# A register load moved in the attention, and a reordered gated collect with extra TensorE columns

## The edit

In the attention the second `READ` (lag 4) moves from behind `middles` and `low` to ahead of them. In both gated stages VectorE's steps are split finer and ordered so that a step and the one that needs its result are not neighbours; the collecting matmuls have lag 4 instead of 3 and come first in TensorE's turn, and the accumulation on VectorE lag 5 instead of 4. TensorE also runs two matmuls over 512 constant columns in each gated turn; nothing reads their result. The loads of the edge matrix in the first gated stage wait for the collecting matmuls, as those of the second did already. `lead` only lengthens the unrolled start of a walk.

```diff
--- before.py
+++ after.py
@@ -96,13 +96,13 @@
 READ = object()
 
 
-def walk(nc, eng, n, steps, blocks=None):
+def walk(nc, eng, n, steps, blocks=None, lead=0):
 
 
 
     depth = max(step[0] for step in steps)
     W = 2 * U if n % U == 0 and (n // U) % 2 else U
-    first = U if depth <= U else 2 * U
+    first = U if max(depth, lead) <= U else 2 * U
     assert depth <= first
     looped = first + (n - first) // W * W
 
@@ -644,14 +644,11 @@
                     sp.dma_start(hs4u[:, s % 4, :], hot_na[bass.ds(k * P, P), :]).then_inc(ht_loaded[s % 4], 16)
                 return step
 
-            def load_edge_hots(hot, hs_no, picked=None):
+            def load_edge_hots(hot, hs_no):
 
 
                 def step(k, s):
-                    if picked is None:
-                        hold(sp, "sp", (sc_done, hs_no * NS + k - 3))
-                    elif not (isinstance(k, int) and k < 4):
-                        hold(sp, "sp", (ht_used, picked * NS + k + 1))
+                    hold(sp, "sp", (sc_done, hs_no * NS + k - 3))
                     sp.dma_start(he4[:, s % 4, :], hot[bass.ds(k * P, P), :]).then_inc(he_loaded[s % 4], 16)
                 return step
 
@@ -673,7 +670,7 @@
                 sp.wait_ge(he_stored[s], NS // 4 * 16)
                 sp.wait_ge(ht_stored[s], NS // 4 * 16)
             spread(HM_G1, row_b)
-            walk(nc, sp, NS, [(0, load_node_hots(KB_G1 + 1)), (0, load_edges(G1_0, WK, gt["msg"], 0)), (2, load_edge_hots(hot_ea, 0, KB_G1 + 1))])
+            walk(nc, sp, NS, [(0, load_node_hots(KB_G1 + 1)), (0, load_edges(G1_0, WK, gt["msg"], 0)), (2, load_edge_hots(hot_ea, 0))], lead=2 * U)
             sp.wait_ge(gt["msg"], NS)
 
             def layer(l):
@@ -1377,15 +1374,19 @@
 
                 walk(nc, pe, NS, [(2, turn_s), (3, pick_max), (2, spread_s), add_up(l + 1, l + 1, ps_att, parts, 5), (1, mask_s), (0, pick_query)])
 
+            def stream(k, s):
+                for _ in range(2):
+                    pe.matmul(psv[:, 0, :], identb[:, :], all_ones, start=True, stop=True)
+
             def summed(hs_no, hl):
                 walk(nc, pe, NS, [add_up(hs_no, hl, ps_sum, parts_conv, 0)])
 
             def gated(c):
                 if c == 0:
-                    steps = [(0, pick_src(HT_G1, 0, G, 4, gt["prod"], 0)), add_up(0, 0, ps_sum, parts, 3)]
+                    steps = [add_up(0, 0, ps_sum, parts, 4), (0, pick_src(HT_G1, 0, G, 4, gt["prod"], 0)), (0, stream)]
                 else:
-                    steps = [(0, pick_src(HT_G2, 1 + L, G, 4, gt["prod"], NS)), add_up(HS_G2, HL_G2, ps_sum, parts, 3)]
-                walk(nc, pe, NS, steps)
+                    steps = [add_up(HS_G2, HL_G2, ps_sum, parts, 4), (0, pick_src(HT_G2, 1 + L, G, 4, gt["prod"], NS)), (0, stream)]
+                walk(nc, pe, NS, steps, lead=2 * U)
 
             project(z, G, adp[0][:, :], G, xt_0)
 
@@ -1847,14 +1848,20 @@
                 cut = (H, 0)[c]
                 base = c * NS
 
-                def logit(k, s):
-                    r, s4 = s % 2, s % 4
+                def product(k, s):
+                    r = s % 2
                     dve.wait_ge(ht_used, kbp_no * NS + k + 1)
                     dve.wait_ge(gathered[s % 8], chunks_landed(ga, k, s))
                     wait(dve, gt["red"], base + k - 1)
                     dve.tensor_tensor(prod2g[:, r], rows8g[:, s % 8, :, WK:WG], psv[:, 4 + r, 0:C8 * G].rearrange("p (j c) -> p j c", c=G), ALU.mult).then_inc(gt["prod"], 1)
+
+                def logit(k, s):
+                    r = s % 2
                     dve.wait_ge(gt["prod"], base + k + 1)
                     dve.tensor_reduce(lg[:, r * C8:(r + 1) * C8], prod2g[:, r], AX.X, ALU.add).then_inc(gt["red"], 1)
+
+                def cut_off(k, s):
+                    r, s4 = s % 2, s % 4
                     dve.wait_ge(gt["red"], base + k + 1)
                     dve.wait_ge(e_loaded[s4], landed((0, 1 + L)[c], k, s, 4))
                     wait(dve, gt["sum"], base + k - 1)
@@ -1872,7 +1879,7 @@
 
                 once, twice = lower(hs_no, weighed, messages)
 
-                steps = [(3, once), (4, READ), (3, twice), (4, add_up(hs_no), True), (0, logit), (1, message)]
+                steps = [(0, product), (3, twice), (0, logit), (5, READ), (2, once), (0, cut_off), (5, add_up(hs_no), True), (1, message)]
                 walk(nc, dve, NS, steps, (DVE_ENGINE, blk_a))
                 dve.wait_ge(acc_done, (hs_no + 1) * NS)
 
@@ -1928,7 +1935,7 @@
                     dve.scalar_tensor_tensor(o, o, cor[:, s % 4:s % 4 + 1], ps_att[0], ALU.mult, ALU.add).then_inc(acc_done, 1)
 
                 once, twice = lower(hs_no, weighed, there)
-                walk(nc, dve, NS, [(0, products), (1, READ), (1, peak), (0, reduced), (1, raised, True), (0, middles), (1, low), (4, READ),
+                walk(nc, dve, NS, [(0, products), (1, READ), (1, peak), (0, reduced), (1, raised, True), (4, READ), (0, middles), (1, low),
                                    (3, twice), (4, add_raised, True), (2, once), (1, shifted)], (DVE_ENGINE, blk_a))
                 dve.wait_ge(acc_done, (hs_no + 1) * NS)
 
```

## What the kernel has to compute

```python
# gated collect (blocks 0 and 2)
gate = silu(edge_attr @ F1W + F1b) @ F2W + F2b
gate = gate + (emb[z[src]] * (emb[z[dst]] @ adapt)).sum(-1, keepdims=True)
msg  = gate * h[dst] * (cw * mj)[:, None]
agg  = segment_sum(msg, src)
...
# attention (block 0, 4 layers)
score = (Q[src] * K[dst]).sum(-1) + 0.1 * (edge_attr * Q[src][:, :40]).sum(-1) + logm[dst]
es    = exp(min(score - segment_max(score, src)[src], 20))
aggi  = segment_sum((es / denom[src])[:, None] * (h[dst] @ Wm), src)
```

## The kernel as it stood

| what | value |
| --- | --- |
| device time, median of 3 | 13686.31 us |
| profiled execution, its time / span | 13701.32 / 13699.6 us |
| busy over the span | PE 79%, DVE 86%, ACT 56%, POOL 54% |
| DMA, mean | 202 GB/s |
| gated stage (3700 to 3800 us), of 100 us | PE 64.36, DVE 94.50, ACT 73.28 busy; granted clock 0.53; DMA share 1.04 |
| gated stage (12600 to 12700 us), of 100 us | PE 63.30, DVE 94.21, ACT 74.08 busy; granted clock 0.50; DMA share 1.02 |
| gated strips from 3520 to 3920 us | 144, 2.78 us each |
| attention with its table spreading (6000 to 6500 us), of 500 us | PE 437.25, DVE 445.68, ACT 339.54 busy; granted clock 0.96; DMA share 0.83 |

### Profiler output for the unedited kernel

The page is one execution under the profiler, slowest core; times in us unless marked ns, Lnnn a source line. Parts: engine busy times, 40 slices in busy tenths (PEclk is TensorE's granted clock), DMA queues, the critical chain, the costliest instruction groups (busy, mean ns, idle before and its releaser), DMA issues.

```text
span 13699.6 us, 632693 instructions
## 1 busy us (share of the span) xinstructions
PE 10854.4 (79%) x197699; PEld 8873.4 (65%) x198735; DVE 11844.5 (86%) x28565; ACT 7629.3 (56%) x27704; POOL 7404.3 (54%) x9217
## 2 busy tenths in 40 slices
PE   4799999667666988898888888798886677676577
PEld 3566666456666766686667766686665666676566
DVE  8688888688898899888998899889998889799997
ACT  0466666376676666666665666566664121167630
POOL 2577777464554655365553555365551545465445
PEclk5555555558656999899998999899996778685596
DMA  9433333666996888578884888488887857589867
GB/s 375 144 84 84 84 85 84 55 177 240 281 286 206 275 203 201 136 304 205 201 203 179 263 202 200 122 324 206 207 198 234 272 180 227 161 299 282 220 211 198
DMA packets 3519427, 2773.33 MB, mean 202 GB/s; under 512 B 2341177, under 2 KB 3123128, under 8 KB 3519018
## 3 DMA queue, kind: packets, MB, share of 16 engines
q1 hardware_dynamic: 2793946, 1087.59, 32.0%
q0 software_dynamic: 236192, 860.68, 22.3%
q10 hardware_dynamic: 489008, 821.78, 16.1%
HBM read 1656.63 MB, written 1112.41 MB: 202 GB/s over the span
## 4 chain that ended last, share of the span: by engine, by line
DVE 27%; PE 27%; issue 15%; DMA 14%; DVEq 7%; SPq 6%; ACT 3%; ACTq 1%; POOL 0%; POOLq 0%
DVE small L1899 8%; DMA chunk_layer_rows<-arena 6%; PE ps L1197 6%; PE ps L1188 5%; DMA arena<-edge_hot_b 3%; DVEq L111 3%; PE ps L1323 3%; DVE arena L1826 3%; PE ps L1288 3%; PE ps L1180 2%; DVE arena L1804 2%; DMA chunk_gated<-arena 1%; DVE small L1857 1%; SPq L581 1%; PE ps L1164 1%
## 5 line engine op out<-in xcount | busy, mean ns | idle before, releaser
L1323 PE MATMUL ps<-arena 128*128 128x49 bf16 x56160 | 2206.6, 200 | 921.6 <-DVE arena L1842 422.6
L1288 PE MATMUL ps<-block_tables,arena 128*128 128x98 bf16 (+2 forms) x56160 | 2436.0, 201 | 581.6 <-DVE arena L1812 278.8
L1288 PEld LDWEIGHTS ps<-block_tables,arena 128*128 128x128 bf16 (+1 forms) x56160 | 2215.9, 99 | 802.2 <-issue 424.6
L1323 PEld LDWEIGHTS ps<-arena 128*128 128x128 fp8e4 x56160 | 1976.7, 106 | 1155.3 <-issue 1073.7
L778 POOL COPY block_tables<-arena 128x294 bf16 (+2 forms) x2340 | 1422.7, 608 | 2225.4 <-PE ps L1288 1333.7
L971 ACT ACTIVATE arena<-ps 128x392 f32<-128x392 f32 (+1 forms) x3900 | 1710.6, 480 | 1033.0 <-PE ps L1288 650.7
L1028 ACT ACTIVATE arena<-arena,small 128x49 f32<-128x49 f32 x8320 | 1997.3, 323 | 100.4
L739 POOL DMA_INDIRECT edge_records<-arena x1563 | 1685.7, 1078 | 567.5 <-issue 332.9
L762 POOL DMA_INDIRECT arena<-chunk_layer_rows,map_a x1040 | 1026.3, 987 | 1635.7 <-ACT arena L1028 1551.1
L1812 DVE TENSOR_SCALAR arena<-arena,iota_row 128x1024 bf16<-128x1024 uint8 x2080 | 1567.9, 754 | 120.8 <-PE ps L1288 76.8
L1831 DVE TENSOR_TENSOR arena<-arena 128x392 f32<-128x392 f32 x2340 | 1340.9, 573 | 367.7 <-issue 322.6
(11 more groups left out here) (337 smaller groups left out, 20349.9 us busy)
## 6 DMA issues: line engine op xcount, KB each, us to landing
chunk_layer_rows<-arena ACTq DMA_DIRECT2D x1040, 392.0 KB, 3.3
arena<-node_hot_a SPq DMA_DIRECT2D x1820, 128.0 KB
arena<-edge_hot_a SPq DMA_DIRECT2D x1560, 128.0 KB
chunk_gated<-arena ACTq DMA_DIRECT2D x520, 324.0 KB, 2.7
arena<-edge_records SPq DMA_DIRECT2D x1040, 160.0 KB
chunk_rows<-arena ACTq DMA_DIRECT2D x780, 196.0 KB, 1.9
arena<-edge_records SPq DMA_DIRECT2D x520, 196.0 KB
arena<-edge_hot_b SPq DMA_DIRECT2D x780, 128.0 KB
```

The source lines that it names most:

```text
L1288: last = pe.matmul(psv[:, 2 * r + j // tpb, (j % tpb) * w:(j % tpb + 1) * w], hot[:, s, j * P:(j + 1) * P], bt4[:, s, i, 0:w], start=i == ...
L1323: last = pe.matmul(to[s % ring], he4j[:, s % 4, j, :], low_part(i, s, j), start=j == 0 and i == 0, stop=j == C8 - 1 and i == 2)
```

## On the chip

Change in run time: +3.4%.

The changed kernel takes 14148.57 us, the median of eight runs (14128.54 to 14159.4), against 13682.75 us for the kernel before (13654.26 to 13700.74, eight runs). The ratio is 1.034, with a 95% interval of 1.0329 to 1.0352: 466 us slower.

A forecast was written before the change was run, and what follows sets the result against it. VectorE was taken to bound most attention turns, with TensorE close behind, and a 2.73 us ring through ScalarE to limit the gated stages. 13686 - 177 - 10 = 13499, so 13500 us, 8 times in 10 between 13340 and 13720.

The forecast's parts named there:

- I count 10 us less for both stages: Gated stages: net gain counted for the finer order and the extra matmuls, 10 us; the gain was at most 26 us.
- ring through ScalarE: Gated stages: `mj`, `raised` 1.90 us, `message` 0.56 us, `mj` again; stays at 2.73 us against a mean turn of 2.78.
- The new order: Gated stages: VectorE, 94% busy with three results feeding the next instruction, should lose about a tenth of its work.
- The extra matmuls: Gated stages: two at 0.42 us each at 1.2 GHz bring TensorE from 1.79 to 2.63 us, just under the ring.
- a higher clock shortens nothing that bounds the stage: Gated stages: if the extra matmuls raise the clock, they cost half, and nothing that bounds the stage gets shorter.
- The register load in the attention, -177 us: Attention: load hides behind `reduced`, most of 0.31 us idle goes; 0.17 us a turn over 1040 turns, 177 us less.
- The way to end slower: Load's idle delays next `peak` (+52 us), matmuls stretch gated turns (+26 us): 13765 us; slower by over 0.3% had 0.16.

## Review

### Why the prediction was wrong

The main cause of the measured outcome is a ring between TensorE and VectorE that the gated change closes. TensorE's collecting matmuls come first in its turn and must wait for one of two accumulator banks; VectorE reads that bank (the accumulation) only near the end of its previous turn, behind its product; and VectorE's next product needs the pick, the matmuls that fetch the collecting nodes' rows, which TensorE does behind the collects. One pass is 4.0 us, and it is one turn, where a turn took 2.8 us before. Over both gated stages that is 2052.0 us against 1450.3, 602 us more. With only the accumulation put back to lag 4, the kernel took 13515 us and a gated turn 2.76 us; with only TensorE's two steps put back in their old order, 13501 us. Either step alone opens the ring, and both times fall below the kernel before, 13659 and 13654 us in the same runs. The lag alone did not close it: the kernel before also read the bank one turn ahead of the collects that need it (lags 4 and 3, now 5 and 4), but its pick stood ahead of the collects, and its accumulation ahead of the product.

Point by point:

- **The step that failed: "I count 10 us less for both stages".** For the gated stages the prediction set the new order of VectorE's steps against a ring through ScalarE (ScalarE's last column, its eight additions for the next strip, VectorE's multiplication by the node values, the last column again: 2.73 us against a turn of 2.78) and took this to be the only ring. It never followed the wait of the collecting matmuls for their bank through the new order of TensorE's and VectorE's steps. The term was -10 us and measured +602.
- **That ring through ScalarE fits as the floor.** With the accumulation put back to lag 4 the turn came to 2.76 us, and the largest wait left on VectorE was the one for ScalarE's eight additions; no run shortened this ring by itself. The two gated stages took 13 us less than before, close to the 10 that were counted. The new order was to take a tenth off VectorE's work; it took about half of that, from 94% of a 2.78 us turn to 91% of 2.76 (226.79 of 250 us busy).
- **The extra matmuls.** They were priced at 0.42 us each at the lower clock. In the changed kernel the pair takes 0.85 us (3803.82 to 3804.67 us of its timeline), so the price holds, though the matmul that it was read from, in the attention, begins at the upper clock (0.98 from 6299.80 to 6300.00 us). That they cost nothing was right: taken out of the changed kernel, the gated stages stayed at 1032 and 1022 us, and added alone to the kernel before they changed nothing (1.0004). That a higher clock shortens nothing that bounds the stage was right in the old order and wrong in the new one once the first ring is open. With lag 4 and the collects first, the kernel took 13610 us without them at a clock of 0.50 and 13515 with them at 0.92: the collects must wait for the second subtraction of the turn before, the pick is behind them and the next product behind the pick, about 3 us in all at the lower clock. In the changed kernel as it stands, where the ring leaves TensorE idle 1.35 us in every turn, they do not raise the clock: it is 0.50.
- **The register load in the attention, -177 us.** The prediction had the load of the block number hide behind a reduction on VectorE. The mechanism was right and the size too large. The 0.31 us a turn of idle time behind the load went, and 0.15 came back behind its new place: the load is hidden in part, not whole. In the three layers that lie inside the loop over the layers, VectorE also idles 0.3 us in every eighth turn where it did not before. The Trainium skill, on the page "Perfetto Trace Analysis", section "DVE / Act Engine Instruction", says that an instruction is pushed into a wait queue and the sequencer is then free for the next one; the trace agrees in so far as 0.15 us of idle time is left with the load behind the reduction, of 0.31 behind two short instructions. The attention takes 129 us less in the changed kernel, 0.12 us a turn against the 0.17 that were counted. Made alone, this change gave 72 us in all, and 62 in the attention of its trace.
- **The way to end slower** that the prediction named (the load's idle time delays the next `peak`, and the matmuls stretch the gated turn to a total of 13765 us) is not what happened: 0.15 us a turn of idle time did move ahead of the subtraction that the next `peak` hangs on, but the attention got faster, and the matmuls stretched nothing.

In sum, the prediction had -177 and -10; the two traces show -129 in the attention, +602 in the gated stages and -21 elsewhere.

What stays open: why the attention gives 62 us when its load is moved alone (4241.2 to 4179.5 us) and 129 in the changed kernel, with the same attention instructions. The difference lies in the first three layers, at a granted clock of 0.93 to 0.94 against 0.95 to 0.97. What makes the clock lower there was not isolated.

### What to carry to other kernels

When a change moves both the order of steps and their lags in a software pipeline, go round every ring of buffers again, not only the one that binds today: for each wait on a freed buffer, write down in which turn of the other engine the freeing happens, and what stands behind the waiting instruction in its own queue. A wait placed first in an engine's turn holds everything behind it, and so does a freeing placed behind the instruction that it ends up holding. So two buffers at the same distance in turns can be slack in one order and set the turn in another. A slack of one turn, from either the lag or the order, was enough to open the ring here; the sign in the profile was that no engine was full and two of them waited for each other once per turn.

### What the runs showed of the hardware that was not expected

Two matmuls over 512 constant columns in each turn took the granted clock of the gated stage from 0.53 to 0.88 in the kernel before, and from 0.50 to 0.92 with lag 4, from the lower level of 1.2 GHz to mostly the upper one of 2.4. Where TensorE waited 1.35 us in every turn, the same matmuls left it at 0.50.

A short idle time of TensorE can come just ahead of a fall to the lower level. In the kernel with only the attention's load moved, TensorE idled 1.07 us before the transpose of the scores at 5164.74, and a microsecond later the clock was at 0.50. This is the idle time of every eighth turn: VectorE had idled 0.30 us ahead of `products` (L1886) at 5161.71. The timeline and the windows view of it:

```profile
5161.71 0.56 DVE L1886 TENSOR_TENSOR arena<-arena,ps 128x392 f32<-128x392 f32 x1 [0.30 <-issue]
...
5164.74 0.22 PE L1350 MATMUL ps<-ident_bf,score_ring 128*16 128x128 bf16 x1 [1.07 <-DVE score_ring L1894]
...
5165.94 1.18 PE L1323 MATMUL ps<-arena 128*128 128x49 bf16 x24
...
5170.84 0.79 PE L1323 MATMUL ps<-arena 128*128 128x49 bf16 x24
```

```profile
5164.00:5165.00 1.00, 0.26 (x5) 0.20 (x6) 0.83 (x5) 0.29 (x1) 0.98 (x1) 1.00 0.92 193
5165.00:5166.00 1.00, 1.00 (x26) 0.86 (x26) 1.00 (x5) 0.43 (x2) 0.39 (x2) 0.98 1.10 228
5166.00:5167.00 1.00, 1.00 (x26) 1.00 (x26) 1.00 (x3) 0.77 (x4) 0.81 (x1) 0.50 0.62 213
```

The 24 collecting matmuls took 1.18 us at the lower level and 0.79 a turn later at the upper one. It is no rule: counted over the first three layers of this kernel, TensorE idled over 1 us 94 times, the clock fell 96 times, and 38 of the falls came within 4.1 us, about a turn, behind such an idle time. In the changed kernel it was 92 times, 37 falls and 35. The Trainium skill describes such a case on the page "TensorE: Matmul & The Clock Gate", section "A second HAM failure mode: psum-queue depth-cycling": frequent small idle times between groups of matmuls make the clock go back and forth. The trace agrees as far as the order of events goes; no run here varied the idle time by itself.
